# Attention's weighted sums with the softmax weights as the stationary operand, and a turn back

## The diff under test

`weighted` swaps its operands: the turned softmax weights of an image (32 columns) are loaded, and the image's value rows (96 columns) stream past them. Four images write four strips of 32 partitions, and the result, token-major, goes to another bank. ScalarE copies it to `out_rows`. A new `back` transposes it on TensorE by four products with the identity. On TensorE `weighted(g - 1)` now stands ahead of `values(g + 1)`, and `back(g - 1)` stands where `weighted(g - 1)` was. Waits that guarded the buffers read by `weighted` now count `weighted_mm`.

```diff
             def weighted(g):
...
                 if g:
+                    pe.wait_ge(out_copied, g)
+                for i in range(GB):
+                    at_q, at_f = i % QI * QP, i // QI * EH
+                    mm = nc.tensor.matmul(bank[5][at_q:at_q + QP, at_f:at_f + EH],
+                                          probs_t[:, g % 2, i // QI, i % QI], v_heads[:, bg % 2, i, h],
+                                          start=True, stop=True)
+                mm.then_inc(weighted_mm, 1)
+
+            def back(g):
+
+                pe.wait_ge(out_copied, g + 1)
+                if g:
                     pe.wait_ge(residual_done, g)
-                for i in range(GB):
-                    mm = nc.tensor.matmul(bank[4][0:EH, i * S:(i + 1) * S], v_heads[:, bg % 2, i, h],
-                                          probs_t[:, g % 2, i // QI, i % QI, 0:S], start=True, stop=True)
+                for c in range(GB // QI):
+                    mm = nc.tensor.matmul(bank[4][0:EH, c * P:(c + 1) * P], out_rows[:, c * EH:(c + 1) * EH],
+                                          ident[:], start=True, stop=True)
                 mm.then_inc(out_mm, 1)
...
                 if g + 1 < GROUPS:
                     scores(g + 1)
+                if 1 <= g <= GROUPS:
+                    weighted(g - 1)
+                if g + 1 < GROUPS:
                     values(g + 1)
                 if g < GROUPS:
                     turned(g)
                 if 1 <= g <= GROUPS:
-                    weighted(g - 1)
+                    back(g - 1)
...
+            def copy_out(g):
+                act.wait_ge(weighted_mm, g + 1)
+                if g:
+                    act.wait_ge(out_mm, g)
+                nc.scalar.copy(out_rows[:], bank[5][:, 0:GB // QI * EH]).then_inc(out_copied, 1)
...
             for g in range(GROUPS):
                 if g + 1 < GROUPS:
                     exp(g + 1)
+                if g:
+                    copy_out(g - 1)
                 act.wait_ge(turned_mm, g + 1)
                 if g >= 2:
-                    act.wait_ge(out_mm, g - 1)
+                    act.wait_ge(weighted_mm, g - 1)
                 nc.scalar.copy(probs_t[:, g % 2].rearrange("p c a q -> p (c a q)"), bank[3][0:HS, :])\
...
+            copy_out(GROUPS - 1)
             square(NBG - 2)
...
-                V_.scalar_tensor_tensor(out=t, in0=bank[4][0:EH, 0:GC].rearrange("p (b s) -> p b s", s=S),
+                V_.scalar_tensor_tensor(out=t, in0=bank[4][0:EH, :].rearrange("p (b q) -> p b q", q=QP)[:, :, 0:S],
```

More of the change, by code:

```diff
@@ L631, in token_attention_phase @@
         probs_t = sb("head_probs_t", [HS, 2, GB // QI, QI, QP])
+        out_rows = sb("out_rows", [P, GB // QI * EH])
         ones = sb("ones", [EH, EH])
@@ L638, in token_attention_phase @@
          up_copied, qm_mm, qm_copied, k_spread, low_spread, v_mm, v_copied, score_mm, top_done, shifted,
-         exp_done, summed, inverted, weights_done, turned_mm, probs_copied, out_mm, residual_done, mean_mm,
+         exp_done, summed, inverted, weights_done, turned_mm, probs_copied, weighted_mm, out_copied, out_mm, residual_done, mean_mm,
          centred, sq_done, var_mm, var_read, rooted, rstd_done, normed, logits_mm, logits_done) = [
@@ L644, in token_attention_phase @@
                  "qm_mm qm_copied k_spread low_spread v_mm v_copied score_mm top_done shifted exp_done summed inverted "
-                 "weights_done turned_mm probs_copied out_mm residual_done mean_mm centred sq_done var_mm var_read rooted "
+                 "weights_done turned_mm probs_copied weighted_mm out_copied out_mm residual_done mean_mm centred sq_done var_mm var_read rooted "
                  "rstd_done normed logits_mm logits_done").split()]
@@ L1082, in value_rows @@
                     if i == 0 and bg >= 2:
-                        dve.wait_ge(out_mm, 2 * bg - 2)
+                        dve.wait_ge(weighted_mm, 2 * bg - 2)
                     mask = row_feat[:].rearrange("p (o f) -> p o f", o=1).to_broadcast([HS, 4, EH])
```

## The computation

```python
attn = jnp.einsum('bhsr,bhrt->bhst', qm, km) * scale
attn = jax.nn.softmax(attn, axis=-1)
out = jnp.einsum('bhst,bhtd->bhsd', attn, v)      # the weighted sums
h = _layernorm(h + out)                           # out back in (image, token, feature)
```

## Where the time went without the edit

| What | Value |
|---|---|
| time, median of 3 (lowest to highest) | 1413.76 us (1410.39 to 1426.02) |
| profiled execution: its time, its span | 1422.26 us, 1420.4 us |
| mean granted TensorE clock | 0.925 |
| TensorE matmul, weight load busy | 1314.6 us, 1263.8 us |
| VectorE, ScalarE, GpSimd busy | 892.4, 480.5, 354.6 us |

### Its profile

The page is one execution under the profiler, slowest core; times in us unless marked ns, Lnnn a source line. Parts: engine busy times, 40 slices in busy tenths (PEclk is TensorE's granted clock), DMA queues, the critical chain, the costliest instruction groups (busy, mean ns, idle before and its releaser), DMA issues. The chain is left out here.

```text
span 1420.4 us, 53121 instructions
## 1 busy us (share of the span) xinstructions
PE 1314.6 (93%) x22365; PEld 1263.8 (89%) x22365; DVE 892.4 (63%) x1522; ACT 480.5 (34%) x1137; POOL 354.6 (25%) x396
## 2 busy tenths in 40 slices
PE   7999999999999999999999997389999899879993
PEld 6899999999999999999999997389999788769993
DVE  1588888888898888898888885001010465451114
ACT  1244334333343334333433343034333221123331
POOL 0011211121122112121121111267777000013431
PEclk9999999999999999999999999589999765559997
DMA  8677777898876899976999972895656000055982
GB/s 292 240 270 275 264 265 272 286 300 277 271 298 240 278 298 297 290 269 249 270 288 293 328 258 67 159 236 162 163 158 177 22 1 1 1 180 188 300 299 95
DMA packets 190776, 315.21 MB, mean 222 GB/s; under 512 B 138200, under 2 KB 147404, under 8 KB 166156
## 3 DMA queue, kind: packets, MB, share of 16 engines
q1 hardware_dynamic: 176588, 278.84, 59.7%
q0 software_dynamic: 12032, 35.40, 8.5%
q10 hardware_dynamic: 2112, 0.39, 0.1%
HBM read 278.11 MB, written 36.47 MB: 221 GB/s over the span
## 5 line engine op out<-in xcount | busy, mean ns | idle before, releaser
L368 PE MATMUL rows<-ktab,fold_y 128*64 128x98 f32 x12288 | 555.8, 247 | 2.9 <-DVE fold_y L429 2.9
L368 PEld LDWEIGHTS rows<-ktab,fold_y 128*64 128x64 f32 x12288 | 533.9, 136 | 3.8 <-issue 3.7
L551 POOL TENSOR_TENSOR power<-token_rows 98x196 f32<-98x196 f32 x192 | 163.7, 852 | 717.0 <-ACT token_rows L504 717.0
L406 PE MATMUL cols<-ktab,fold_x 128*64 128x98 f32 (+1 forms) x6144 | 297.3, 248 | 0.8 <-issue 0.7
L406 PEld LDWEIGHTS cols<-ktab,fold_x 128*64 128x64 f32 (+1 forms) x6144 | 271.6, 124 | 13.4 <-issue 13.4
L425 DVE TENSOR_TENSOR fold_y<-image 128x1024 f32<-128x1024 f32 x192 | 233.3, 1215 | 31.9 <-DMA image<-in_x 31.8
L440 DVE TENSOR_TENSOR fold_x<-rows,high 128x392 f32<-128x392 f32 x384 | 199.2, 560 | 77.1 <-PE rows L368 71.6
L429 DVE TENSOR_TENSOR fold_y<-image 128x1024 f32<-128x1024 f32 x192 | 232.9, 1213 | 0.0
L496 ACT COPY second<-cols 98x196 f32<-98x196 f32 x192 | 61.9, 322 | 390.3 <-PE cols L406 390.3
L732 PE MATMUL bank<-weight,by_sign 128*128 128x192 f32 x864 | 168.9, 354 | 18.8 <-ACT by_sign L930 18.3
L732 PEld LDWEIGHTS bank<-weight,by_sign 128*128 128x128 f32 x864 | 161.4, 266 | 21.5 <-ACT by_sign L930 20.8
(11 more groups left out here) (163 smaller groups left out, 959.1 us busy)
## 6 DMA issues: line engine op xcount, KB each, us to landing
image<-in_x SPq DMA_DIRECT2D x192, 1024.0 KB, 6.5
w_fc<-in_w_fc SPq DMA_DIRECT2D x24, 576.0 KB, 3.9
w_proj<-in_w_proj SPq DMA_DIRECT2D x24, 576.0 KB, 6.3
weight<-in_tok_w SPq DMA_DIRECT2D x12, 432.0 KB, 5.4
power<-mags SPq DMA_DIRECT2D x24, 147.0 KB
power<-last_mags SPq DMA_DIRECT2D x15, 220.5 KB
power<-mags SPq DMA_DIRECT2D x14, 220.5 KB
power<-mags SPq DMA_DIRECT2D x28, 110.2 KB
```

What stands on the lines that cost most here:

```text
L368: mm = nc.tensor.matmul(parity(rows_ps[i][h][m:m + MH, j * U:(j + 1) * U], g), fold_y[:, i, 2 * g + a, q * P + m:q * P + m + MH], ktab[:, ...
L406: mm = nc.tensor.matmul(parity(cols_ps[slot][m:high, t * U:(t + 1) * U], g), fold_x[:, i, 2 * g + a, t * V + m:t * V + high], ktab[:, 2 * ...
L551: ins = nc.gpsimd.tensor_tensor(power2[:, i].rearrange("p (w v) -> p w v", w=2), squares[:, i, :, 0:V], squares[:, i, ::-1, V:U], ALU.add)
```

## Timing with the edit

New time over old: 0.9856, so faster.

The changed kernel takes 1395.47 us (median of 4 runs, 1392.29 to 1398.32); the kernel before, timed along with it, takes 1418.75 us (1410.39 to 1426.02). The ratio is 0.9856, with a 95% interval of 0.9807 to 0.9905: faster by 1.4%. Ratios here are those on record for the runs in the fast state, and need not equal the quotient of the medians. The profiled execution took 1393.0 us, its span is 1391.2 us (before: 1420.4), its mean granted clock 0.948 (before: 0.925).

What follows compares the result with a forecast made beforehand. TensorE was taken to set the attention stage's pace: 3.05 us for 3.41 us a group saves 2.9 us, less about 1 us behind the last group, net about 2 us, giving 1410.5 us, between 1403 and 1417 us.

Steps and rivals of the forecast that it cites:

- 0.36 us a group, 2.9 us in all: Attention stage, TensorE: new products and turn back cost 3.05 us a group against 3.41 us for the old products.
- a net of 2 us: Whole kernel: 2.9 us saved over eight groups, less about 1 us for ScalarE's copy exposed behind the last group.
- if the extra early work lifts the clock during the values, several microseconds more come off: Attention loop: weighted sums issued ahead of the values might raise TensorE's clock there, saving several microseconds beyond the net.
- the likeliest case: Whole kernel: net gain about 2 us, time 1410.5 us; within 1% of before was given chance 0.92.
- The price of the new pair: Attention groups, TensorE: new products priced like the scores, 1.44 us, turn back like the turned weights, 1.61 us, per group.
- where the old sums ran quickly the gain is about nothing: Groups whose old weighted sums took 2.82 us: about no gain; at the lower clock, 1.8 us a group.
- TensorE paced the stage: Attention stage, some 110 us: TensorE busy 13.34 of 15 us shown, VectorE 8.87 us, ScalarE 4.67 us.
- ScalarE's copy would be hidden but for the last group: Attention loop: the 0.585 us copy hides behind 5.44 us of values; behind the last group about 1 us is added.
- The feared way to slower: Every group: turn back waits for ScalarE's copy, 1.2 us times eight, against 2.9 us saved; time then 1420 us.

## Review

### Why the prediction was wrong

**The main cause is the clock of work that the change did not touch.** The kernel went from 1418.75 to 1395.47 us because TensorE's granted clock, which fell to 0.50 behind the old weighted sums of six of the eight groups (the last two ran at 0.50 throughout), now stays at 1.00 through most of the attention stage (mean 0.60 before, 0.83 after, over the stage). The unchanged value products fell from 43.6 to 29.4 us, the scores from 11.5 to 8.6, the turned weights from 12.9 to 8.4: 21.6 us together, against 11.4 us for the weighted sums themselves. Of the 21.6, 4.5 us lie ahead of the first weighted sums, where both kernels issue the same products and the clock happened to rise earlier in the profile after; 17.1 us are left. The cause was shown by giving the old products more columns to stream, 80 in the mean for 17, with loads, roles and place unchanged: though that is more work, the kernel took 1401.94 us against 1417.81, ratio 0.9882 (0.9793 to 0.9972), and the values 29.8 us. With 17 columns in the same layout it took 1413.45 us, ratio 0.9983 (0.994 to 1.0026), no gain, though the clock rose early in its profile too.

**The step that failed** is the sum over the changed instructions alone, "0.36 us a group, 2.9 us in all", with a net of 2 us. It let the rest of the loop keep its clock: what the products do to their neighbours stood at nothing in it. The forecast, 1410.5 us, lay only 3.3 us below the 1413.76 us then known. The prediction did say that "if the extra early work lifts the clock during the values, several microseconds more come off", but left it outside the likeliest case, tied it to the earlier place, and undersized it. It was the larger part, and it came from the products: with the new products and the turn back in the old place the kernel took 1399.43 us, while the old products in the new place made it slower, 1430.11 us.

The profile before held the warning. Each of the six runs of 32 old products at 2.4 GHz (2.82 us) was followed by a fall of the clock, once during a wait of 1.66 us and five times with no idle time on TensorE, and wherever 16 records of the values came behind it they took 5.44 or 5.45 us. The Trainium skill ("TensorE: Matmul & The Clock Gate", section "Part 1: The HAM clock gate") says that the low clock is the default and that activity releases it; both traces agree in so far as the clock comes back from 0.50 to 1.00 while TensorE is at work, as behind the values that took 5.45 us. Its table gives idleness as the way back down. Here the clock fell while the records show TensorE busy for 2.00 of every 2 us, so the idle time that the records show does not decide it. The ends of these records are modelled, though, and they cannot show whether the array stood idle between short streams.

**The price of the new pair was mis-sized.** It was taken as 1.44 us for the products and 1.61 us for the turn back, means over stretches at both clocks, from rows of a kernel whose clock was low for most of them. Measured are 7.5 / 8 = 0.94 us and 8.4 / 8 = 1.05 us. That "where the old sums ran quickly the gain is about nothing" was wrong as well: at 2.4 GHz the old sums took 2.82 us and the new pair 0.85 + 1.04 = 1.89 us.

**What was right**: that TensorE paced the stage (its busy time fell by 35.5 us and the stage by 30.0), and that ScalarE's copy would be hidden but for the last group, where 0.60 us showed for the 1 us forecast. The feared way to slower, a wait for the copy in every group, cost 4.8 us of idle time where the products stood directly ahead of the turn back, half of the 9.6 us feared, and it was outweighed.

What stays open: which property of the short streams lets the clock fall was not separated further, and part of each profile is chance. The new products stream more columns, load fewer and take less time than the old, and which of the three keeps the clock of the changed kernel up was not tested; the streams alone were enough in the old products. After the change the clock still fell, once during a wait of 3.42 us for ScalarE's squares. Of the 6.5 us between the old products with more columns streamed and the change (medians of runs on different occasions), 24.2 - 15.9 = 8.3 us less busy time of TensorE in the weighted sums is the likely source; nothing was run to separate it.

### What to carry to other kernels

Read the granted clock around a group of products, not only its own time: if it falls each time behind one group, price that group with what it does to its neighbours. Products with long loads and short streams are suspects; swapping the operands, or streaming more columns where that costs little (here 3.02 us for 2.82), can be worth more than the instructions say. A price taken from the mean of a group that ran at both clocks is good only at the same mixture, so take rows at each level.

### What the runs showed of the hardware

The clock of a TensorE that shows no idle time in its records moved between 1.00 and 0.50 and back within one iteration, and 16 records of one shape took 5.45 us at 0.50 and 2.85 to 3.08 us at 1.00. Streaming 80 columns in the mean in place of 17 behind a 96-column load cost only 3.02 us for 2.82 per 32 records at 2.4 GHz. The kernel whose clock cycled also varied more: 1410.39 to 1426.02 us over 4 runs, against 1392.29 to 1398.32 over 4 of the changed one. And the first scores began anywhere from 1118.98 to 1125.98 us in the six profiles, though the work ahead of them is the same, so the stage's own stretch (123.2 and 93.2 us) is a safer comparison than the spans, if not free of chance either: 4.5 us of it lie ahead of the first changed product.
